# A bidirectional weighted-sum mixer with a ternary feed-forward on one core: decay from one table load, a float32 first bank, and three hidden tiles of batch 2 ahead of the last sums

### What does this kernel compute?

```python
def _bi_wkv(r, k, v, w, u, time_emb):
    tf = jax.nn.sigmoid(jnp.sum(time_emb, axis=-1))[:, None, None]
    decay = jnp.exp(-jnp.exp(w.astype(jnp.float32)))[None, :] * (0.5 + 0.5 * tf[:, :, 0])
    kf = k.astype(jnp.float32)
    vf = v.astype(jnp.float32)
    ek = jnp.exp(jnp.minimum(kf, 30.0))
    ekv = ek * vf

    def step(carry, x):
        a, b = carry
        ekv_t, ek_t = x
        a = a * decay + ekv_t
        b = b * decay + ek_t
        return ((a, b), (a, b))
    ...
    _, (nf, df) = lax.scan(step, init, (ekv_t, ek_t))
    _, (nb, db) = lax.scan(step, init, (ekv_t, ek_t), reverse=True)
    ...
    euk = jnp.exp(jnp.minimum(u.astype(jnp.float32)[None, None, :] + kf, 30.0))
    num = nf + nb - ekv + euk * vf
    den = df + db - ek + euk
    base = jax.nn.sigmoid(r.astype(jnp.float32)) * (num / jnp.maximum(den, 1e-08))
    out = base * (0.8 + 0.2 * tf)
    return out.astype(r.dtype)
...
def _L0_ffn_ref(x, gate_w, up_w, down_w, gate_s, up_s, down_s):
    ...
    g = jnp.einsum('th,ih->ti', xf, gate_w) * gate_s
    u = jnp.einsum('th,ih->ti', xf, up_w) * up_s
    hdn = jax.nn.silu(g) * u
    out = jnp.einsum('ti,hi->th', hdn, down_w) * down_s
    return out.reshape(b, s, -1)
# k and v are both fside_BxSxS_0, time_emb is cond_512
x = x + _L0_ffn_ref(_L0_cond_ref(x, fside_BxSxS_0, fside_BxSxS_0, L0_cond_w, L0_cond_u, cond_512), ...)
```

### What was edited?

- The condition no longer has a tensor and a load of its own: it is four more columns of the channel table `chan`, and TensorE sums it from there.
- In the opening ScalarE does the exponential of chunk 0 ahead of the tanh; VectorE clamps both chunks first, then does the product of chunk 0, then the decay and its fill. The gain, (1 - d/4)(1 + d/4) with d the stored decay times four, is now (d - 4)(-d/16 - 1/4): one operation on GpSimd and one on VectorE, between the two scans.
- TensorE computes the `y_hi` part of bank 0 of batch 0 with the float32 weights before the flag is read (`first_bank`), with the sums for the flag between its two halves. ScalarE sums the low halves of the second weight chunk ahead of the decay fill of batch 1, and VectorE makes the flag ahead of the values of batch 1.
- In stage 3 VectorE does three of the hidden products of batch 2 after the backward scan of batch 3, ahead of the sums of batch 3, and the other three after them.
- `WHOLE` is 4: four tiles of batch 2's down projection run in float32 ahead of the gate and up projection of batch 3, and one full tile and the tail follow in parts.
- The store of batch 2 is issued on ScalarE's queue, no longer on SyncE's.

```diff
--- before.py
+++ after.py
@@ -31,12 +31,12 @@
 
 SPLIT = (2, 3)
 
-WHOLE = 3
+WHOLE = 4
 ON_POOL = 4
 LO_PARTS = {2: ((WHOLE, NF),), 3: ((0, 3), (3, NF))}
 
 
-def build(nc, x_in, k_in, cond_in, chan_in, wgu_in, wd_in, out):
+def build(nc, x_in, k_in, chan_in, wgu_in, wd_in, out):
     F32, F32R, I32, U16 = mybir.dt.float32, mybir.dt.float32r, mybir.dt.int32, mybir.dt.uint16
     BF16 = mybir.dt.bfloat16
     ACT = mybir.ActivationFunctionType
...
@@ -68,7 +68,7 @@
         ew = sb("ew", [P, HC])
         dw = sb("dw", [P, HC])
         decay4 = sb("decay4", [P, HC, B])
-        gain = sb("gain", [P, 3, HC, B])
+        gain = sb("gain", [P, 2, HC, B])
         gu_scale = sb("gu_scale", [P, B, 2 * NJ])
         wsum = sb("wsum", [P, 1 + HC])
         wjunk = sb("wjunk", [P, 1 + HC, max(NJ * H, (2 * NF + 1) * P)], BF16)
...
@@ -169,7 +169,7 @@
             load(x, x_in, 3, x_in_s)
             sp.wait_ge(wd_s, 16)
             sp.dma_start(wd_hi[:, :, :].bitcast(F32), wd[:, :, :]).then_inc(wd_hi_s, 16)
-            for b in range(B - 1):
+            for b in range(B - 2):
                 sp.wait_ge(res_s, HC * (b + 1))
                 sp.dma_start(out[:, b], res[:, b % 2]).then_inc(out_s[b % 2], 16)
             for c in range(HC):
@@ -202,11 +202,9 @@
                 pool.wait_ge(cap_s, b - 1)
                 nc.gpsimd.tensor_tensor(bonus[:, b % 2], euk[:, b], k[:, b], ALU.mult).then_inc(bonus_s, 1)
 
+
             pool.wait_ge(scal_v, 1)
-            nc.gpsimd.tensor_scalar(gain[:, 0], decay4[:, :, :], -0.25, 1.0, ALU.mult, ALU.add).then_inc(gain_s, 1)
-            nc.gpsimd.tensor_scalar(gain[:, 1], decay4[:, :, :], 0.25, 1.0, ALU.mult, ALU.add).then_inc(gain_s, 1)
-            pool.wait_ge(gain_s, 2)
-            nc.gpsimd.tensor_tensor(gain[:, 2], gain[:, 0], gain[:, 1], ALU.mult).then_inc(gain_s, 1)
+            nc.gpsimd.tensor_scalar(gain[:, 0], decay4[:, :, :], -0.0625, -0.25, ALU.mult, ALU.add).then_inc(gain_s, 1)
             for b in range(2, B):
                 pool.wait_ge(sg_s, NJ * (b - 2) + 1)
                 if b == 2:
@@ -224,7 +222,6 @@
         @block.scalar
         def _(act):
             act.dma_start(chan[:, :], chan_in).then_inc(chan_s, 16)
-            act.dma_start(cond[:, :], cond_in).then_inc(cond_s, 16)
             act.preload_act_table_set("exp_and_others")
 
             def exp_k0(c):
@@ -257,9 +254,9 @@
                 n = 1 + sum(c >= c1 for _, c1 in scans(b))
                 act.wait_ge(fwd_s, scans_before(b) + n)
                 if b == 0 and c == 0:
-                    act.wait_ge(gain_s, 3)
+                    act.wait_ge(gain_s, 2)
                 nc.scalar.activation(fwd[:, b % 2, c, :, 0:T], fwd[:, b % 2, c, :, 0:T], ACT.Copy,
-                                     scale=gain[:, 2, c, b:b + 1]).then_inc(scaled_s, 1)
+                                     scale=gain[:, 1, c, b:b + 1]).then_inc(scaled_s, 1)
 
             def reciprocals(b):
                 if b == 0:
@@ -296,9 +293,9 @@
             nc.scalar.activation(ew[:, :], col(C_W, HC), ACT.Exp).then_inc(scal_a, 1)
             act.wait_ge(scal_a, 1)
             nc.scalar.activation(dw[:, :], ew[:, :], ACT.Exp, scale=-1.0).then_inc(scal_a, 1)
+            exp_k0(0)
             act.wait_ge(csum_s, 1)
             nc.scalar.activation(tf[:, 0], dn[:, 0, 0:B], ACT.Tanh, scale=0.5).then_inc(scal_a, 1)
-            exp_k0(0)
             exp_k0(1)
             act.wait_ge(zeros_s, 1)
             act.wait_ge(scal_v, 1)
@@ -313,8 +310,8 @@
             weight_lows(wgu[:, 0], wgu_s[0], 0)
             reciprocals(0)
             exp_k(1)
+            weight_lows(wgu[:, 1], wgu_s[1], 1)
             decays(1)
-            weight_lows(wgu[:, 1], wgu_s[1], 1)
             exp_uk(1)
             exp_k(2)
             exp_uk(2)
@@ -343,6 +340,8 @@
                 silu(B - 1, j)
             for j in range(ON_POOL, NJ):
                 h_lead(B - 1, j)
+            act.wait_ge(res_s, HC * (B - 1))
+            act.dma_start(out[:, B - 2], res[:, B % 2]).then_inc(out_s[B % 2], 16)
 
         @block.vector
         def _(dve):
@@ -457,21 +456,25 @@
 
             dve.wait_ge(k_in_s[0], 16)
             for c in range(HC):
-                if c == 1:
+                nc.vector.tensor_scalar(kc[:, 0, c], k[:, 0, c], 30.0, None, ALU.min).then_inc(kc_s, 1)
+            dve.wait_ge(zeros_s, 2)
+            for c in range(HC):
+                dve.wait_ge(ek_s, c + 1)
+                nc.vector.tensor_tensor(ek[:, 0, c, 1, 0:T], ek[:, 0, c, 0, 0:T], k[:, 0, c],
+                                        ALU.mult).then_inc(ekv_s, 1)
+                if c == 0:
                     dve.wait_ge(scal_a, 3)
                     nc.vector.scalar_tensor_tensor(decay4[:, :, :], tf[:, 0].unsqueeze(1).broadcast_to([P, HC, B]),
                                                    3.0, dw[:, :].unsqueeze(2).broadcast_to([P, HC, B]),
                                                    ALU.add, ALU.mult).then_inc(scal_v, 1)
-                nc.vector.tensor_scalar(kc[:, 0, c], k[:, 0, c], 30.0, None, ALU.min).then_inc(kc_s, 1)
-            dve.wait_ge(zeros_s, 2)
-            dve.wait_ge(scal_v, 1)
-            nc.vector.tensor_scalar(dk[:, 0, 1:1 + ROW].rearrange("p (s t) -> p s t", s=2)[:, :, 0:T],
-                                    decay4[:, 0, 0:1].unsqueeze(2).broadcast_to([P, 2, T]), 0.25, None,
-                                    ALU.mult).then_inc(dk0_s, 1)
-            for c in range(HC):
-                dve.wait_ge(ek_s, c + 1)
-                nc.vector.tensor_tensor(ek[:, 0, c, 1, 0:T], ek[:, 0, c, 0, 0:T], k[:, 0, c],
-                                        ALU.mult).then_inc(ekv_s, 1)
+                    dve.wait_ge(scal_v, 1)
+                    nc.vector.tensor_scalar(dk[:, 0, 1:1 + ROW].rearrange("p (s t) -> p s t", s=2)[:, :, 0:T],
+                                            decay4[:, 0, 0:1].unsqueeze(2).broadcast_to([P, 2, T]), 0.25, None,
+                                            ALU.mult).then_inc(dk0_s, 1)
+                else:
+                    dve.wait_ge(gain_s, 1)
+                    nc.vector.scalar_tensor_tensor(gain[:, 1], decay4[:, :, :], 4.0, gain[:, 0],
+                                                   ALU.subtract, ALU.mult).then_inc(gain_s, 1)
                 forward(0, c)
             clamp(1)
             backward(0, 0)
@@ -481,8 +484,8 @@
             gated(0)
             clamp(2)
             quotient_parts(0)
+            weigh(0)
             weigh_values(1)
-            weigh(0)
             forward(1)
             nc.vector.tensor_scalar(tf[:, 1], tf[:, 0], 0.05, 0.45, ALU.mult, ALU.add).then_inc(scal_v, 1)
             bonuses(1)
@@ -492,13 +495,17 @@
             clamp(3)
             for b in range(1, B):
                 backward(b)
+
+                ahead = 3 if b == B - 1 else 0
+                for j in range(ahead):
+                    hidden(b - 1, j)
                 sums(b)
                 if b == 1:
                     gated(1)
                     weigh(1)
                 if b == 2:
                     result(0)
-                for j in range(NJ):
+                for j in range(ahead, NJ):
                     hidden(b - 1, j)
                 if b + 1 < B:
                     forward(b + 1)
@@ -519,12 +526,24 @@
         @block.tensor
         def _(pe):
 
+            def first_bank():
+                pe.wait_ge(yhi_s, 1)
+                for c in range(HC):
+                    pe.wait_ge(wgu_s[c], 16)
+                for s in range(2):
+                    for c in range(HC):
+                        nc.tensor.matmul(gu[0][:, s], wgu[:, c, s], y_hi[:, 0, c].bitcast(F32),
+                                         start=s == 0 and c == 0, stop=False)
+                    if s == 0:
+                        total_lows(0)
+
+
 
             def gate_up(b, w_gu, as_read):
                 for part, ready in ((y_hi, yhi_s), (y_lo, ylo_s)):
                     pe.wait_ge(ready, b + 1)
                     first, final = part is y_hi, part is y_lo
-                    for j in range(NJ):
+                    for j in range(1 if b == 0 and first else 0, NJ):
                         if b >= 1 and first:
                             pe.wait_ge(hdn_s, NJ * (b - 1) + j + 1)
                         n = 2 if j < NF else 1
@@ -605,10 +624,10 @@
                 return part
 
             pe.wait_ge(ones_s, 1)
-            pe.wait_ge(cond_s, 16)
-            nc.tensor.matmul(dn[:, 0, 0:B], ones[0:COND, :], cond[:, :], start=True, stop=True).then_inc(csum_s, 1)
+            pe.wait_ge(chan_s, 16)
+            nc.tensor.matmul(dn[:, 0, 0:B], ones[0:COND, :], chan[0:COND, NC:NC + B], start=True, stop=True).then_inc(csum_s, 1)
             pe.wait_ge(scal_a, 3)
-            total_lows(0)
+            first_bank()
             pe.wait_ge(wgu_hi_s, 16 * HC)
             pe.wait_ge(flag_s, 1)
             rests = pe.value_load(flag_i[0:1, 0:1], min_val=0, max_val=1)
```

(9 more changed lines are left out.)

### Where does the old version spend its time?

How to read it: one execution, slowest core, us unless ns; L and a number is a source line. 1 busy time by engine, 2 the same in 40 slices (tenths; PEclk the granted TensorE clock), 3 DMA queues, 4 the chain that set the end, 5 groups by cost and what they waited for, 6 DMA issues and landing times.

```text
span 70.5 us, 884 instructions
## 1 busy us (share of the span) xinstructions
PE 42.8 (61%) x280; PEld 38.6 (55%) x280; DVE 57.7 (82%) x89; ACT 51.8 (73%) x86; POOL 17.3 (25%) x23
## 2 busy tenths in 40 slices
PE   0003000000109999999999969999957999998200
PEld 0002000000009989988599758779936799996100
DVE  0011999999999898999999999999999996999700
ACT  0722948999999995997999999399799973933000
POOL 2000400000000000999400299940007000670000
PEclk9999999999999999999999999999999999999985
DMA  0689999999874000000000030000300000000233
GB/s 2 189 171 238 407 409 432 412 274 364 323 314 188 0 0 0 9 0 0 0 0 5 5 149 9 0 0 0 149 0 0 0 0 9 0 0 0 84 116 117
DMA packets 2967, 7.71 MB, mean 109 GB/s; under 512 B 528, under 2 KB 784, under 8 KB 2960
## 3 DMA queue, kind: packets, MB, share of 16 engines
q1 hardware_dynamic: 2736, 7.60, 30.4%
q10 hardware_dynamic: 224, 0.01, 0.2%
HBM read 4.34 MB, written 1.05 MB: 76 GB/s over the span
## 4 chain that ended last, share of the span: by engine, by line
DVE 53%; PE 18%; issue 11%; DMA 7%; POOL 2%; ACT 2%; DVEq 1%; ACTq 1%
PE gu L533 13%; DVE ek L375 10%; DVE hdn L428 9%; DVE fwd L369 9%; DMA cond<-cond_in 7%; PE dn L550 4%; DVE res L451 4%; DVE prod L413 3%; DVE rest L416 3%; DVE y_hi L410 3%; DVE bonus L393 3%; DVE h_lo L437 2%; POOL h_hi L221 2%; ACT sg L281 1%; DVE y_lo L418 1%
## 5 line engine op out<-in xcount | busy, mean ns | idle before, releaser
L550 PE MATMUL dn<-hdn,wd 128*128 128x256 f32 (+1 forms) x60 | 14.0, 384 | 2.2 <-DVE hdn L428 2.2
L533 PE MATMUL gu<-y_hi,wgu_hi 128*128 128x256 f32 x88 | 13.5, 318 | 1.9 <-issue 1.9
L533 PEld LDWEIGHTS gu<-y_hi,wgu_hi 128*128 128x128 f32 x88 | 12.6, 223 | 3.0 <-issue 2.7
L550 PEld LDWEIGHTS dn<-hdn,wd 128*128 128x128 f32 (+1 forms) x60 | 11.0, 189 | 4.5 <-issue 2.2
L281 ACT ACTIVATE sg<-gu,gu_scale 128x256 f32<-128x256 f32 (+1 forms) x24 | 10.2, 472 | 3.0 <-PE gu L533 3.0
L428 DVE SCALAR_TENSOR_TENSOR hdn<-gu,gu_scale,sg 128x256 f32<-128x256 f32 (+1 forms) x24 | 10.7, 481 | 1.0 <-ACT sg L281 0.9
L533 PE MATMUL gu<-y_lo,wgu_hi 128*128 128x256 f32 x88 | 11.2, 284 | 0.0
L533 PEld LDWEIGHTS gu<-y_lo,wgu_hi 128*128 128x128 f32 x88 | 10.8, 194 | 0.0
L375 DVE TENSOR_TENSOR_SCAN ek<-dk,fwd 128x1028 f32<-128x1028 f32 (+1 forms) x5 | 9.3, 1865 | 0.3 <-ACT fwd L261 0.3
L369 DVE TENSOR_TENSOR_SCAN fwd<-dk,ek 128x1028 f32<-128x1028 f32 (+1 forms) x5 | 9.4, 1872 | 0.1
L597 PE MATMUL dn<-wsum,ones 128*1 128x1 f32 x10 | 0.5, 163 | 12.5 <-ACT wjunk L292 12.5
(11 more groups left out here) (60 smaller groups left out, 72.6 us busy)
## 6 DMA issues: line engine op xcount, KB each, us to landing
wgu<-wgu_in SPq DMA_DIRECT2D x2, 704.0 KB, 8.0
wgu_hi<-wgu SPq DMA_DIRECT2D x2, 704.0 KB, 4.7
k<-k_in SPq DMA_DIRECT2D x4, 256.0 KB, 5.9
x<-x_in SPq DMA_DIRECT2D x4, 256.0 KB, 6.8
wd<-wd_in SPq DMA_DIRECT2D x1, 768.0 KB, 7.2
wd_hi<-wd SPq DMA_DIRECT2D x1, 768.0 KB, 3.8
out<-res SPq DMA_DIRECT2D x3, 256.0 KB, 2.3
out<-res SPq DMA_DIRECT2D x2, 128.0 KB, 2.8
```

The source lines that it names most:

```text
L533: last = nc.tensor.matmul(gu[j][:, s], w_gu[:, c, 2 * j + s], as_read(part[:, b % 2, c]), start=first and s == 0 and c == 0, stop=final an ...
L550: last = nc.tensor.matmul(dn[:, c], wd[0:rows, j, c * P:(c + 1) * P], hdn[0:rows, b % 2, j], start=j == 0 and c == 0, stop=j == NF and c = ...
```

### What were the times without the change?

| what | value |
|---|---|
| time, median of 3 runs | 72.1 us (71.85 to 72.3) |
| the profiled execution: its own time, its span | 72.34 us, 70.5 us |
| VectorE (DVE) busy | 57.7 us, 82% |
| ScalarE (ACT) busy | 51.8 us, 73% |
| TensorE (PE) busy | 42.8 us, 61% |
| GpSimd (POOL) busy | 17.3 us, 25% |
| VectorE busy from 8.00 to 16.00 us | 7.90 us |
| first gate and up matmul of batch 0 | starts at 21.27 us, 22 of them take 5.05 us |
| share of the chain that ended last | DVE 53%, PE 18%, issue 11%, DMA 7% |
| granted TensorE clock of the run, of full speed | 0.984 |

### Faster or slower?

New time over old: 0.9727, so faster.

The changed kernel takes 69.95 us (median, 69.83 to 70.08), beside 71.97 us (71.43 to 72.30) for the kernel before in the same comparison: ratio 0.9727, 95% interval 0.9662 to 0.9791. The profiled execution took 69.83 us with a span of 68.0 us, against 72.34 and 70.5 us. Some executions of a kernel were over 1.5% slower than its fastest one; the medians given here and the ratios leave these out. VectorE is busy 57.2 us (84%), ScalarE 51.1, TensorE 45.4, GpSimd 16.6.

What follows compares the result with a forecast made beforehand. VectorE was taken to set the pace from the first scan to batch 3. From 72.1 us, 1.75 off for the earlier start, 0.15 added for batch 3 and 0.7 off for the end gave 69.8 us, range 68.7 to 71.0.

Steps and rivals of the forecast that it cites:

- The largest term: Opening: first scan near 6.2 instead of 7.92 us, plus a vanished 0.31 us wait, saving 1.75 us in all.
- the end: Last stores: batch 2's store on ScalarE's queue frees up to 1.4 us for batch 3's; 0.7 us counted as gain.
- batch 3: Last stage: three products ahead of the sums make numerator and GpSimd's gate late, costing 0.15 us.
- VectorE passes an earlier start on to the end: First scan to batch 3: VectorE sets the pace, so an earlier first scan moves nearly everything.
- The new order of the opening: Opening: exp of chunk 0 precedes tanh, the product fits behind exp, decay and fill follow; first scan near 6.2 us.
- The gain row: Between the first two scans: it adds 0.2 us, so the second ends about 1.45 us earlier.
- The float32 bank and the flag "hide": Batch 0: both should hide inside the 1.5 us before TensorE's 21.27 us start and TensorE's slack.

### Why the prediction came out near the time, and which terms of it were wrong

The forecast was 69.8 us and the kernel took 69.95 us. The largest term and its mechanism were right. Of the two smaller terms, the end (-0.7 us) was wrong and batch 3 (+0.15 us) had about its size from a wrong cause; several errors cancelled.

**The main cause is the condition's load.** The decay that every scan needs waits for the sum of the condition. In the kernel before, that 1 KB came by a load of its own behind the channel table's, and the sums started at 6.04 us; as columns of the table it is there at 4.36 us. Put back alone into the changed kernel, the load brings the time to 71.64 us (ratio to the kernel before 0.9979, interval 0.9941 to 1.0017): without the merged load the other parts together give no gain clear of noise (0.4 us at the end of the interval; the condition landed 0.4 us later in that kernel's trace than in the kernel before). Merged alone into the kernel before, it gives 69.90 us beside 71.56 us (0.9786, 0.9733 to 0.9839); the whole change gave 0.9727 (0.9662 to 0.9791), and the intervals overlap.

**VectorE passes an earlier start on to the end: right.** The forecast took VectorE for busy throughout, so that whatever the first scan gains arrives at the end. The first scan starts 1.75 us earlier, as forecast (near 6.2 us; 6.17 measured), and the last pair of results 1.83 us earlier. On the way 0.31 us is lost to the flag, which the float32 bank makes late, and 0.65 us is won around batch 0's hidden products: their 0.31 us wait for the SiLU goes, and they run back to back (2.6 instead of 2.8 us). This needs none of the other parts: with the condition merged alone that wait goes too, and the products start at 26.33 us, against 26.32 us with everything changed. About 0.25 us is given back in batch 3.

**The new order of the opening: worth little once the condition is early.** The forecast put the first scan near 6.2 us by adding up the work behind the table; the durations that it names come to 5.98 us, so some 0.2 us of it was not accounted for. With the condition on a load of its own, the new order (exponential and product ahead of the decay) cut the time from the condition's sums to the first scan from 1.88 to 1.53 us. With the condition merged it was 1.90 us in the old order and 1.81 us in the new: 0.1 us. And the kernel with merged condition and the old order starts its last results at 63.63 us, against 63.87 us with everything changed, though its first scan is 0.33 us later, 0.24 us of it because its table landed later (sums at 4.60 against 4.36 us).

The gain row, a small product that the change puts on VectorE, was put at 0.2 us between the scans and costs nothing there: both kernels have 1.58 us from scan to scan, as the row starts while the product finishes. The forecast's own figures, 1.72 us at the first scan (7.92 less 6.2) less 0.2, give 1.52 us at the second and not its 1.45; with 1.52 the term would have been 1.83 us.

**The float32 bank and the flag "hide": half right.** TensorE has the slack that the forecast gave it. But the flag's sums stand between the two halves of the bank, and VectorE waits 0.18 us for them. Without the bank the first hidden product of batch 0 starts 0.2 us sooner and the kernel takes 70.14 us (69.65 to 70.19), beside 69.95 us (69.83 to 70.08) with it: the times do not tell them apart.

**Batch 3: the term of +0.15 us had the wrong cause.** The forecast was that three hidden products ahead of the sums make the numerator and GpSimd's gate late, and `y_hi` with them. `y_hi` did come 0.14 us later relative to the rest, but not through the late numerator and GpSimd's gate: the gate was done at 53.18 us, and the row waits for ScalarE's reciprocal, done at 53.40. With the old order and three float32 tiles the gate is done 1.05 us sooner and `y_hi` starts at 53.42 instead of 53.44 us. In the traces the move of three products and the fourth float32 tile are worth nothing in either direction; the times (70.29 us without them, 69.82 to 70.81) do not resolve it. What makes the reciprocal 0.14 us late is ahead of this stage: TensorE's 44 gate and up products of batch 2 run from 44.67 to 50.10 us, 5.43 us, against 5.28 us before (46.76 to 52.04), both at a granted clock of 1.00:

```profile
46.76 2.78 PE L533 MATMUL gu<-y_hi,wgu_hi 128*128 128x256 f32 x22
49.38 2.66 PE L533 MATMUL gu<-y_lo,wgu_hi 128*128 128x256 f32 x22
```

The same 44 products take 5.43 to 5.49 us in the changed kernel and in each of the four that undo one part of it (the load, the store, the last stage, the float32 bank), and 5.27 to 5.28 us in the kernel before and in the two that add only the store or only the condition; from batch 3's forward scan to its `y_hi` it is 12.33 to 12.39 us in the five and 12.19 to 12.20 us in the three. That leaves the new order of the opening and around the flag, which no run took back alone, or chance: in the kernel with only the store moved, the products of batch 3 took 5.45 us, against 5.26 us in the kernel before. Why they are slower is open.

**The end: the term of -0.7 us was wrong.** The forecast was that batch 2's store on ScalarE's queue frees the first store of batch 3. It read one trace, in which the first store of batch 3 was issued in 1.83 us behind batch 2's store in the same queue, and took the queue for the cause. The two traces seem to confirm it: from the last result to the end of the span it was 3.9 us before and 3.3 us after. But the move of the store alone gives 71.30 us beside 71.56 us, ratio 0.9986 (0.9944 to 1.0028): 0.1 us by the ratio, at most 0.4 by the interval. And the same issue took 1.33 and 1.41 us in two kernels with that store on SyncE's queue and 0.95, 1.00, 1.00, 1.30 and 1.47 us in five with it on ScalarE's, the 1.30 us with the store alone moved. The ranges overlap, so the queue is not the whole cause; whether it is a part of it, one trace of each kernel cannot tell. The 1.83 us was a sample at the long end, from an execution (72.34 us) at the upper end of its kernel's runs. The Trainium skill's page "DMA: Bandwidth & Descriptors" (section "Issuing engines are not separate DMA queues") states that transfers started by different engines run on the same 16 DMA engines, and that starting them on several engines saves only time on the sequencer, "which is usually small relative to the DMA itself"; the 0.1 us of the store moved alone agrees with it.

**How the sum still fitted.** The forecast was 72.1 - 1.75 + 0.15 - 0.7 = 69.8 us: 1.6 us up to the last result and 0.7 us behind it. In the traces the last results come 1.83 us earlier, 0.23 us more than that, and the kernel before took 71.97 us in the comparison, 0.13 us less than 72.1. The medians fell by 2.02 us, which leaves an estimated 0.2 us for the end (2.02 less 1.83), 0.5 us less than forecast; the other two errors filled most of it. The estimate is rough, as it takes the traced executions for typical up to the last result: with the condition merged alone the last results came 2.07 us earlier in the trace, and the median fell by 1.7 us. Two more errors cancelled inside the 1.6 us: some 0.3 us was to be lost at the gain row and was not, and 0.31 us was lost at the flag, for which the forecast had nothing. That the number is within 0.15 us is in this part luck; that the condition's load carries the gain is not.

### What carries over to other kernels?

When one engine is busy from end to end, look for the last input that its first long operation waits for: here 1 KB with a load of its own cost about 1.7 of 72 us, and putting it beside data that lands earlier gave it back. Whether that load issued ahead of the table's would have done as well was not run. Work moved ahead in a stage is worth nothing unless it moves what the next stage waits for last, so name that wait first. A single long instruction at the end of one trace is a sample: look at it in several executions before a forecast counts on it.

### What did the runs show of the hardware?

- The 1 KB condition, issued second on ScalarE's queue, landed 4.6 to 5.1 us after its issue in the three traces that have it, longer than the 9 to 11 KB channel table issued first on that queue (3.4 to 3.8 us in all eight traces). The Trainium skill's page "DMA: Bandwidth & Descriptors" (section "Anatomy of one DMA — SWDGE (gpsimd) path") states for transfers issued by GpSimd that the fixed part of a transfer, about 2.0 us, lies mostly in completion. These loads were issued on ScalarE's queue, while other loads were in flight; the table's took 1.7 to 1.9 times that and the smaller one of the condition 2.3 to 2.6 times.
- The time from the last result to the end follows the issue of the first store of batch 3 (start of the last pair of results plus its 0.87 us, to the end of the span): 1.83 us of issue with 3.9 us, 1.47 with 3.7, 1.41 with 3.5, 1.33 with 3.45, 1.30 with 3.5, 1.00 with 3.3, 0.95 with 3.2. What makes an issue long was not found.
- The first 22 float32r products of batch 0 took 5.05 us in the kernel before, 5.06 us without the float32 bank and 4.10 us with the condition merged alone, after 1.6 to 1.95 us of idle TensorE each; as many products of the same shape take 2.77 to 2.88 us in batch 2. The granted clock reads 1.00 in all of these stretches, so it does not show what makes the first ones slow.
